# Lane constants in two parts, wave borders on ScalarE, and warm matmuls between the context transposes

**Profile.** How to read it: one execution, slowest core, us unless ns; L and a number is a source line. 1 busy time by engine, 2 the same in 40 slices (tenths; PEclk the granted TensorE clock), 3 DMA queues, 4 the chain that set the end, 5 groups by cost and what they waited for, 6 DMA issues and landing times.

```text
span 618.3 us, 7831 instructions
## 1 busy us (share of the span) xinstructions
PE 470.4 (76%) x2124; PEld 277.6 (45%) x2124; DVE 285.5 (46%) x1523; ACT 241.6 (39%) x446; POOL 237.3 (38%) x226
## 2 busy tenths in 40 slices
PE   7999585667000001848999999999999999999994
PEld 6999564434000001325455544444444444444441
DVE  6768899999988885999951400000000000000000
ACT  4557774545300000583778332222222222222221
POOL 5550230000000000004443456668666865766643
PEclk8999988767555555877999999999999999999998
DMA  8964368510060003466978857787778876877864
GB/s 292 344 214 137 88 180 241 154 27 2 0 256 16 1 1 142 167 242 222 282 188 265 268 104 138 138 165 139 123 142 160 143 138 128 152 138 137 146 103 57
DMA packets 56438, 92.41 MB, mean 149 GB/s; under 512 B 19285, under 2 KB 19285, under 8 KB 56237
## 3 DMA queue, kind: packets, MB, share of 16 engines
q0 software_dynamic: 18016, 43.00, 36.5%
q1 hardware_dynamic: 33853, 40.51, 19.8%
q10 hardware_dynamic: 4528, 8.41, 4.0%
HBM read 50.68 MB, written 41.21 MB: 149 GB/s over the span
## 4 chain that ended last, share of the span: by engine, by line
PE 55%; DVE 31%; DMA 6%; issue 4%; ACT 3%; ACTq 0%; SPq 0%; POOL 0%; POOLq 0%; DVEq 0%
PE psum L1693 41%; PE psum L1678 5%; DVE met L925 5%; DVE waves L839 4%; DVE tokens L928 3%; DVE tokens L863 3%; PE psum L1468 2%; DMA dist_rows<-work 2%; DVE shf L830 2%; DVE tokens L842 2%; DVE tokens L987 2%; PE psum L1620 2%; DVE tokens L833 2%; DMA tokens<-in_x_dram 1%; DMA tokens<-x_rows,gather_ids 1%
## 5 line engine op out<-in xcount | busy, mean ns | idle before, releaser
L1693 PE MATMUL psum<-big,tokens 128*128 x624 | 280.7, 593 | 0.0
L1693 PEld LDWEIGHTS psum<-big,tokens 128*128 128x128 f32 x624 | 112.6, 190 | 112.7 <-issue 112.7
L643 POOL DMA_INDIRECT tokens<-x_rows,gather_ids x78 | 79.1, 1014 | 45.3 <-DVE add_ids L1129 14.3
L656 POOL DMA_INDIRECT out_dram<-work,add_ids x40 | 63.2, 1580 | 54.4 <-DMA out_dram<-work,add_ids 23.2
L656 POOL DMA_INDIRECT out_dram<-prow,add_ids x38 | 59.9, 1577 | 45.3 <-DMA out_dram<-prow,add_ids 11.0
L663 POOL DMA_DIRECT2D out_dram<-tokens x2 | 1.8, 910 | 171.6 <-DVE tokens L987 171.6
L1402 ACT ACTIVATE work<-psum,tile_shares 128x512 f32<-128x512 f32 x40 | 27.5, 686 | 99.1 <-PE psum L1693 93.5
L1402 ACT ACTIVATE prow<-psum,tile_shares 128x512 f32<-128x512 f32 x38 | 26.0, 686 | 92.1 <-PE psum L1693 92.1
L1363 ACT ACTIVATE stage<-tokens,nm 128x512 f32<-128x512 f32 x32 | 21.6, 713 | 98.3 <-DVE tokens L987 98.2
L1678 PEld LDWEIGHTS psum<-ident,tokens 128*128 128x128 f32 x312 | 39.3, 143 | 38.6 <-issue 35.9
L1589 PE MATMUL psum<-side,work 128*128 128x2 f32 x8 | 1.9, 356 | 70.7 <-DVE work L946 70.7
(11 more groups left out here) (315 smaller groups left out, 617.9 us busy)
## 6 DMA issues: line engine op xcount, KB each, us to landing
tokens<-in_x_dram SPq DMA_DIRECT2D x16, 1024.0 KB, 10.7
stage<-in_L_ffn_expert_w_dram ACTq DMA_DIRECT2D x8, 1024.0 KB, 6.0
x_rows<-stage SPq DMA_DIRECT2D x32, 256.0 KB, 2.4
out_dram<-tokens SPq DMA_DIRECT2D x6, 1024.0 KB, 7.8
tokens<-dist_rows SPq DMA_DIRECT2D x52, 64.0 KB, 2.2
dist_rows<-work SPq DMA_DIRECT2D x16, 160.0 KB, 2.0
out_dram<-tokens POOLq DMA_DIRECT2D x2, 1024.0 KB, 5.1
dist_rows<-prow SPq DMA_DIRECT2D x5, 256.0 KB, 9.4
```

What stands on the lines that cost most here:

```text
L643: pool.indirect_dma_start(out=xin[:, n % UX, :], out_offset=None, in_=x2_d[b][:, :], in_offset=bass.IndirectOffsetOnAxis(ap=gids[:, b, j:j ...
L656: pool.indirect_dma_start(out=out_d.rearrange("b t c -> (b t) c"), in_=yout(n), in_offset=None, out_offset=bass.IndirectOffsetOnAxis(ap=ai ...
L1693: ins = nc.tensor.matmul(psum[:, UP + n % UP, :], xinT[:, n % UX, c, :], expT[:, bass.ds(own, 1), c, :].rearrange("p o d -> p (o d)"), sta ...
```

**Timings so far.**

| what | us |
|---|---|
| median of three runs (lowest to highest) | 621.41 (620.58 to 621.87) |
| the profiled execution / its span | 620.15 / 618.3 |
| lane constants on VectorE | 53.22 to 57.55 |
| the last group's evictions on VectorE | 68.07 to 70.53 |
| scan of wave step 8, the first of the second chunk | 77.22 |

**Task.**

```python
D = sqrt(maximum(aa + bb - 2.0 * (ctx @ layernorm(x).T), 0))        # 154 x 2048 distances, per batch
R[i, j] = D[i, j] + min(R[i-1, j], R[i, j-1], R[i-1, j-1])          # warping cost, then traced back
path = backtrack(R)
expanded[j] += ctx[i]            for (i, j) on path
x = x + tanh(g_xattn) * expanded
logits = layernorm(x) @ gate_w.T;  w = softmax(top_2(logits))
x = x + tanh(g_ffn) * sum_e w_e * (layernorm(x) @ expert_w[e])
```

**Change tried.** The lane constants become two functions, called after group 2 (`lane_classes`) and after group 3 (`lane_columns`), each behind the statistics that are taken there. The edge column of the distance ring is written by one ScalarE instruction after the last roots, and VectorE waits for its semaphore. Four wave steps, 0 to 3, come before the last group's first evictions, and step 4 between its halves. Two 128x128 matmuls on the identity are added behind the gate's transposes, and two behind the first two context transposes.

```diff
@@ -412,11 +412,11 @@
         right = [max(q - 1, 0) for q in range(NB)]
 
         CONSTS = 14
-        AHEADS = 5
         WARM = 10
         TR = (0, 1, 2, 3)
         AT = (4, 5, 6, 7)
         CG_AT = 0
+        EARLY = 4
         RING = (4, 5, 0, 1, 2, 3)
         AR = len(RING)
         SQUARED = [[], [], [16, 17], [18, 19], [20, 21, 22], [23, 24, 25], [26, 27], [28, 29, 30], [31]]
@@ -780,46 +780,44 @@
             ctx_norms()
             for i in range(2):
                 stats(i)
-            for i in range(AHEADS):
+            def lane_classes():
+                v.wait_ge(s_const, CONSTS)
+                v.tensor_copy(columns[:, :], counting[:, 1:W1])
+                link(v.tensor_scalar(third[:, :], thirds[:, :], 0.0, None, ALU.is_ge))
+                link(v.tensor_reduce(cls, third[:, :], AX.X, ALU.add))
+                link(v.scalar_tensor_tensor(cls, cls, -3.0, thirds[:, 0:1], ALU.mult, ALU.add))
+                link(v.tensor_scalar(cls, cls, 3.0, None, ALU.add))
+                link(v.tensor_scalar(leave, cls, 2.0, None, ALU.is_equal))
+                link(v.tensor_tensor(size, cls, leave, ALU.add))
+                link(v.tensor_scalar(size, size, 1.0, 0.5, ALU.add, ALU.mult))
+                link(v.scalar_tensor_tensor(leave, leave, -6.0, cls, ALU.mult, ALU.add))
+                link(v.tensor_scalar(leave, leave, 1.0, CODE / 2, ALU.add, ALU.mult))
+
+            def lane_columns():
+                link(v.tensor_scalar(base, size, CODE, None, ALU.mult))
+                link(v.reciprocal(per, size))
+                link(v.tensor_scalar(lanei[:, 1:2], lanei[:, 0:1], NB - 1, None, ALU.bitwise_and))
+                link(v.tensor_copy(blk, lanei[:, 1:2]))
+                link(v.tensor_scalar(blk, blk, -float(W), float(W * (NB - 1)), ALU.mult, ALU.add))
+                link(v.tensor_scalar(offs, blk, -2.0, None, ALU.add))
+                link(v.scalar_tensor_tensor(offs, offs, sign, offj, ALU.mult, ALU.add))
+                v.memset(codes[:, 0:1], 0.0)
+                link(v.tensor_scalar(codes[:, 1:W1 + 1], counting[:, :], CODE, size, ALU.add, ALU.mult))
+                link(v.tensor_scalar(col2[:, :], counting[:, 0:W], blk, 2.0, ALU.add, ALU.mult))
+                for k, f in enumerate((1.0, -0.5, -4.0 * W)):
+                    ins = v.tensor_scalar(eye[:, k, :], ident[:, :], f, None, ALU.mult)
+                ins.then_inc(s_lane, 1)
+
+            for i in range(NG - 1):
                 squares_by_token(i)
                 if i + 2 < NG:
                     stats(i + 2)
-
-            v.wait_ge(s_const, CONSTS)
-            v.tensor_copy(columns[:, :], counting[:, 1:W1])
-
-            link(v.tensor_scalar(third[:, :], thirds[:, :], 0.0, None, ALU.is_ge))
-            link(v.tensor_reduce(cls, third[:, :], AX.X, ALU.add))
-            link(v.scalar_tensor_tensor(cls, cls, -3.0, thirds[:, 0:1], ALU.mult, ALU.add))
-            link(v.tensor_scalar(cls, cls, 3.0, None, ALU.add))
-            link(v.tensor_scalar(leave, cls, 2.0, None, ALU.is_equal))
-            link(v.tensor_tensor(size, cls, leave, ALU.add))
-            link(v.tensor_scalar(size, size, 1.0, 0.5, ALU.add, ALU.mult))
-            link(v.scalar_tensor_tensor(leave, leave, -6.0, cls, ALU.mult, ALU.add))
-            link(v.tensor_scalar(leave, leave, 1.0, CODE / 2, ALU.add, ALU.mult))
-            link(v.tensor_scalar(base, size, CODE, None, ALU.mult))
-            link(v.reciprocal(per, size))
-            link(v.tensor_scalar(lanei[:, 1:2], lanei[:, 0:1], NB - 1, None, ALU.bitwise_and))
-            link(v.tensor_copy(blk, lanei[:, 1:2]))
-            link(v.tensor_scalar(blk, blk, -float(W), float(W * (NB - 1)), ALU.mult, ALU.add))
-            link(v.tensor_scalar(offs, blk, -2.0, None, ALU.add))
-            link(v.scalar_tensor_tensor(offs, offs, sign, offj, ALU.mult, ALU.add))
-            v.memset(codes[:, 0:1], 0.0)
-            link(v.tensor_scalar(codes[:, 1:W1 + 1], counting[:, :], CODE, size, ALU.add, ALU.mult))
-            link(v.tensor_scalar(col2[:, :], counting[:, 0:W], blk, 2.0, ALU.add, ALU.mult))
-            for k, f in enumerate((1.0, -0.5, -4.0 * W)):
-                ins = v.tensor_scalar(eye[:, k, :], ident[:, :], f, None, ALU.mult)
-            ins.then_inc(s_lane, 1)
-            for i in range(AHEADS, NG - 1):
-                squares_by_token(i)
-                if i + 2 < NG:
-                    stats(i + 2)
-
-
-            dedge = flat[:, dlo:dlo + DR * CS * W1].rearrange("p (n w) -> p n w", w=W1)[:, :, 0]
-            v.wait_ge(s_tr, CH * NG)
-            link(v.memset(dedge, 0.0))
-            link(v.tensor_scalar(dedge, dedge, edge, None, ALU.add))
+                if i == 2:
+                    lane_classes()
+                if i == 3:
+                    lane_columns()
+
+            v.wait_ge(s_edge, 1)
 
             def step(s):
                 up = rring[:, (s - 1) % RR, :]
@@ -842,13 +840,13 @@
                     v.tensor_tensor(mtab[:, s - 1, 2:W + 2], up[:, 0:W], mring[:, (s - 1) % 3, 1:W1],
                                     ALU.is_lt).then_inc(s_flag, 1)
 
-            for s in range(0, 2):
+            for s in range(0, EARLY):
                 step(s)
             squares_by_token(NG - 1, (0, 1))
-            step(2)
+            step(EARLY)
             squares_by_token(NG - 1, (2, 3))
             last_squares_by_row()
-            for s in range(3, NS):
+            for s in range(EARLY + 1, NS):
                 step(s)
             v.wait_ge(s_row, NS)
             v.tensor_tensor(mtab[:, NS - 1, 2:W + 2], rring[:, (NS - 1) % RR, 0:W], mring[:, (NS - 1) % 3, 1:W1],
@@ -1192,6 +1190,13 @@
                 rows = aT[:, b, :, h * H:(h + 1) * H]
                 nc.scalar.mul(rows[:, :, ::-1] if h else rows, got, -2.0).then_inc(s_aT, 1)
 
+            def wave_border():
+
+                act.wait_ge(s_tr, CH * NG)
+                dedge = flat[:, dlo:dlo + DR * CS * W1].rearrange("p (n w) -> p n w", w=W1)[:, :, 0]
+                nc.scalar.activation(dedge, counting[:, 0:DR * CS], ACT.Identity, scale=0.0,
+                                     bias=edge).then_inc(s_edge, 1)
+
             def context_norms_turned():
                 act.wait_ge(s_aab, 1)
                 nc.scalar.copy(aab[0:HP, :], psum[0:HP, 7, P:P + B]).then_inc(s_aab, 1)
@@ -1254,6 +1259,7 @@
                 roots(i - 1)
                 if i == NG - 1:
                     roots(i)
+                    wave_border()
                 if i == 4:
                     act.wait_ge(s_aTp, 2 * B)
                     for e in range(2):
@@ -1483,8 +1489,12 @@
             for _ in range(WARM):
                 nc.tensor.matmul(psum[:, 3, 0:P], ident[:, :], ident[:, :], start=True, stop=True)
             gate()
+            for _ in range(WARM // 4):
+                nc.tensor.matmul(psum[:, 3, 0:P], ident[:, :], ident[:, :], start=True, stop=True)
             for n in range(B):
                 context(n)
+            for _ in range(WARM // 4):
+                nc.tensor.matmul(psum[:, 3, 0:P], ident[:, :], ident[:, :], start=True, stop=True)
             transposes(0)
             for n in range(B, 2 * B):
                 context(n)
```

**Outcome.** Run time stayed within half a per cent, down by 0.32%.

The changed kernel takes 619.33 us (median of 20 runs, 618.38 to 621.69) against 621.35 us for the kernel before (20 runs, 619.77 to 623.84). The ratio is 0.9968 with a 95% interval of 0.9955 to 0.998, which is 2.0 us less (1.2 to 2.8).

What follows compares the result with a forecast made beforehand. Up to about 75 us a relay between TensorE, VectorE, ScalarE and the distance stores bounds the kernel, then VectorE's wave steps. The sum 1.1 + 0.2 - 0.1 = 1.2 us leads from 621.4 to 620.2 us, range 618.7 to 621.3.

Steps and rivals of the forecast that it cites:

- 0 us on the warm matmuls: First group's transposes: 1.75 instead of 3.53 us, but the 1.8 us is lost to ScalarE's wait for a distance store.
- 1.1 us of the 4.3 us of lane constants on the path: Ahead of group 5: moving 4.3 us of VectorE work gains only TensorE's 1.1 us wait for the evictions behind it.
- 0.2 us on the end of the last products and the store behind them: Before wave step 8: TensorE's last products end earlier, and with the store behind them give perhaps 0.2 us more.
- VectorE's surplus: Ahead of the last evictions VectorE gains some 0.5 us; its remaining surplus only lengthens the 0.86 us wait at step 8.
- feared delay of the last evictions: Two early steps delay last evictions, last store and read before step 8 by over 1.1 us: 621.8 us; slower: 0.07.
- 0.1 us for the new places: Idle time before group 3's and 4's evictions, 3.95 and 2.30 us, takes parts of 1.9 and 2.4: at most 0.1.
- the wave steps carry whatever was gained to the end: From about 75 us, VectorE's wave steps pass any earlier gain on to the kernel's end; forecast gain 1.2 us.

**Why the prediction was right in direction and short in size.**

The main cause of the faster kernel is the place of the lane constants. With everything else of the change kept and the two lane parts put back behind group 4, the kernel took 622.64 us against 622.18 for the kernel before (ratio 0.9998, 0.9978 to 1.0019); with them moved, the whole change measured 0.9968 (0.9955 to 0.998). From the landing of the first distance store to wave step 8 the traces of seven kernels have 39.8 to 40.1 us with the lane constants in the old place and 37.8 to 38.0 in the new one, whatever else was changed; to TensorE's products of group 6 it is 21.4 to 21.6 and 19.7 to 19.8. The run times alone do not show it for the lane constants by themselves: moved alone, the kernel took 621.47 us against 621.77 (0.9988, 0.9965 to 1.0011).

- **The prediction put 0 us on the warm matmuls, since ScalarE waits for a distance store that lands when it will.** The traces bear this out. With the matmuls the first transposes take 1.9 us and without them 2.9 to 3.5; the store is issued earlier and ScalarE waits longer for it (4.30 instead of 2.25 us), and group 4's products begin at 43.42 and 43.43 us. Added alone, they left step 8 at 77.27 us against 77.22; the change without them measured 0.9967, with them 0.9968. Added alone they did measure 0.9979 (0.996 to 0.9998). There the 35 runs of before lie in two groups, 16 of them above 622.9 us, against 1 of 12 with the matmuls above 622; the medians of the lower groups are 620.81 and 620.83 us. So their faster front gave no gain that these rows show; whether they change how often a run falls in the upper group stays open.

- **It put 1.1 us of the 4.3 us of lane constants on the path, read from TensorE's wait ahead of group 6's products.** The step was right in kind, and it is the term that was mis-sized: the wait is 1.6 us. It measured 1.58, 1.58 and 1.59 us in three other kernels with the lane constants in the old place. In the trace of before it was 1.06 because TensorE itself reached that point late: it began group 4's products 6.08 us behind the landing of the first distance store, where all seven other kernels have 5.52 to 5.62 us. Its first transposes there began at 10.27 us, after a wait of 0.89 us for the input, and took 3.53 us, with a granted clock of 0.50, the lower level of 1.2 GHz, from 11 to 13 us. The clock alone does not make the lateness: with only the border and the steps moved the first transposes took 2.85 us at the same 0.50, but began at 9.46 us, and the wait was 1.58. A wait that is read from one execution is the difference of two arrivals, and here the waiting engine was late too. With the lane constants computed twice in their old place, 4.3 us more of VectorE, this wait grew by the full 4.3 us, to 5.87.

- **It put 0.2 us on the end of the last products and the store behind them.** About 0.4 us came out: the whole of 2.07 us at step 8 less the 1.69 us at group 6's products. Which part of the change it comes from is not shown. With the lane constants alone moved, TensorE's idle time ahead of the last turned-back group fell from 0.97 to 0.54 us; with the border and the early steps alone it fell to 0.54 us too, yet step 8 moved by 0.08 us. From that group's start to step 8 the traces have 6.69 to 7.31 us, so the landing of the last store and of the read back varies by more than this term.

- **It expected VectorE's surplus to become a wait at step 8.** It did: 2.31 us after, 0.86 before, and 2.47 with border and steps alone, in which the scan stood at 77.22 us as before. The feared delay of the last evictions by the two early steps did not come; with border and steps alone the last turned-back group started 0.15 us earlier.

- **It allowed 0.1 us for the new places.** The first lane part took 3.3 us there instead of 1.8, but ScalarE's roots still came 2.81 us behind it; the second ended as the roots came. The cost was below 0.05 us.

- **It took it that from about 75 us the wave steps carry whatever was gained to the end.** In the two profiled executions that holds to about 328 us and not behind it, so this step failed for single executions. Wave step 8 is 1.62 us earlier in the changed kernel, and the same ScalarE instruction starts 2.10 us earlier near 328 us, but GpSimd issues the gather of rows that TensorE waits for only 0.60 us earlier. Before and after:

```profile
328.95 0.73 ACT L1349 ACTIVATE aT<-tokens,nm 128x512 f32<-128x512 f32 x1
...
336.74 0.98 POOL L643 DMA_INDIRECT tokens<-x_rows,gather_ids  x1 [6.00 <-PE psum L1678]
...
344.43 0.66 PE L1678 MATMUL psum<-ident,tokens 128*128 128x128 f32 x4 [1.01 <-DMA tokens<-x_rows,gather_ids]
```

```profile
326.85 0.73 ACT L1355 ACTIVATE aT<-tokens,nm 128x512 f32<-128x512 f32 x1
...
336.14 0.98 POOL L643 DMA_INDIRECT tokens<-x_rows,gather_ids  x1 [6.64 <-ACT aT L1355]
...
343.93 0.72 PE L1688 MATMUL psum<-ident,tokens 128*128 128x128 f32 x4 [2.60 <-DMA tokens<-x_rows,gather_ids]
```

At 344 us 0.50 us is left. From that instruction to the gather it is 7.8 to 7.9 us before and with border and steps alone, and 8.6 to 9.3 us in the six other kernels, also in those without an earlier front; what the gather waits for there stays open. The median of 20 runs did move by 2.0 us, but with late stages that take or give 1 to 2 us in one execution, its closeness to the 2.07 us of the traces is partly luck.

So the sum should have been 1.7 us for the lane constants and 0.4 us that are not assigned, 2.1 us instead of 1.2. The gain of 2.0 us lies within the predicted range, and the likeliest time of 620.2 us was 0.9 us too high.

**What to carry to other kernels.**

Small work that depends on nothing nearby belongs where its engine waits anyway, and what it costs in the old place is the wait of the next engine, not its own duration: 4.3 us of work cost TensorE 1.7 us here. Read such a wait in more than one execution, or check whether the waiting engine was itself late. An anchor inside the trace, here a store's landing, told apart 1.7 us with a spread of 0.2 us, where intervals of the run times are 2.4 to 2.9 us wide with 12 runs. Once an engine already waited, every further microsecond counted in full here, and in the profiled execution with the lane constants doubled TensorE's slower products came on top.

**What the runs showed of the hardware that I had not expected.**

**GpSimd holds VectorE up.** The border took 1.88 us for 32 numbers per partition on VectorE, from 64.40 to 66.28 us. GpSimd ran memsets and casts almost without a pause just then; its last ones in the kernel before:

```profile
64.95 0.89 POOL L597 CAST tokens<-lane_values 128x108 bf16<-128x108 f32 x1
65.42 0.62 POOL L598 MEMSET tokens<- 128x216 bf16 x1
65.97 0.25 POOL L600 MEMSET tokens<- 9x192 f32 x1
```

They end at 66.22 us. With the lane constants twice over the border met only the end of that block, on GpSimd and on VectorE:

```profile
71.23 0.25 POOL L600 MEMSET tokens<- 9x192 f32 x1
```

```profile
71.34 0.26 DVE L823 TENSOR_SCALAR tokens<-tokens,lane_values 128x32 f32<-128x32 f32 x1
```

It took 0.26 us. With the lane constants alone moved it took 1.39 us, ending at 64.12 us, and GpSimd's block ended at 64.07. The same is seen in the moved lane constants: two of those shown take 0.61 and 0.70 us while GpSimd works (until 38.77 us), against 0.16 in the old place. The Trainium skill, "SBUF — State Buffer", section "Who interferes with whom", has VectorE and GpSimd share a port pair that one of them locks; the trace agrees, with 1.88 against 0.26 us for one instruction. Taking the border off VectorE thus took away a wait; with two early steps in its place, that moved step 8 by 0.08 us.

**TensorE's clock after a wait.** Behind its wait of 5.87 us TensorE was granted 0.50 of its clock, the level of 1.2 GHz, and the next 32 products took 6.32 instead of 4.65 us, in the kernel with the lane constants doubled. The Trainium skill, "TensorE: Matmul & The Clock Gate", section "What's actually happening", says that the low level is the default and that activity lifts it; the trace agrees, with 1.00 again from 68 us. The same thing late in the kernel makes the profiled executions differ. Near 344 us TensorE waits for gathered rows, 1.0 us before and 2.6 after; the stretch 340 to 350 us before and after:

```profile
340.00:350.00 10.00, 8.99 (x47) 4.69 (x47) 6.09 (x12) 4.22 (x7) 3.44 (x3) 1.00 1.02 337
```

```profile
340.00:350.00 10.00, 7.40 (x24) 3.29 (x23) 5.96 (x11) 1.71 (x4) 3.17 (x4) 0.83 0.90 284
```

From the end of this wait to the end of the span it is 618.3 - 344.43 = 273.9 us before and 619.4 - 343.93 = 275.5 after. The other profiles fall on the same two values: 273.8 us where the clock stayed at 1.00 (warm matmuls alone, border alone, no warm matmuls), 275.6 to 275.7 where it fell to 0.83 or 0.84 (lanes alone, lanes twice, lanes put back). So this fall costs 1.6 to 1.9 us. It came after waits of 1.98, 2.19, 2.60 and 2.64 us and did not come after 1.88 and 2.33, so the wait's length alone does not decide it. The kernel whose lane constants were doubled also waited 2.64 us although it reached that stretch 6.8 us later, so the longer wait is not the earlier front's doing alone. How often each outcome occurs in the two kernels is not shown, since only one execution of each is profiled. The 20 times of the changed kernel do lie in two groups, 14 up to 619.80 us and 6 from 620.70, as do those of before, 15 up to 622.01 and 5 from 622.67. The medians of the lower groups are 619.07 and 620.93 us, of the upper 621.14 and 623.28; if the groups are these outcomes, the change gains 1.9 to 2.1 us in either, and their shares add little to the 2.0 us.
